# A graph, attention and expert layer on one core: residual rows added by TensorE, sorts and loads moved, last tile in halves

## The chip, the core and the metric

The kernel runs on one core of a Trainium2 chip. The metric is the device time of one execution in microseconds (us); all times below are in us unless marked ns. The engines are named as in the profile: PE is TensorE (PEld its weight loads), DVE is VectorE, ACT is ScalarE, POOL is GpSimd, SP is SyncE, which here only issues DMAs.

## The reference

The input is 1250 rows x of 512 columns and some 21,000 edges sorted by destination. The layer is, shortened:

```python
xn  = layernorm(x)
# graph part: normalized rows gathered along the edges, averaged per node
h    = layernorm(xn) * gamma + beta
mean = segment_sum(h[src], dst) / max(count, 1)
gnn  = relu(mean @ W_l.T + b_l + h @ W_r.T) + xn
# linear attention, 16 heads, on the same xn
q, k, v = relu(xn Wq), relu(xn Wk), xn Wv
mix  = (q (k^T v) / (q (k^T 1) + eps)) @ proj.T + proj_b
x1   = x + gnn + mix
# product-key experts on y = layernorm(x1): 8 heads, two halves of 256 keys each
s0, s1 = scores of each half;  top 16 of each;  top 16 of the sums of pairs
w   = softmax(the 16 sums);   index = ix0 + ix1          # below 512
out = x1 + sum over heads and picks of  w * gelu(y . down[index]) * up[index]
```

## The kernel before

The 1250 rows are ten tiles of 125. A first phase (to about 110 us) normalizes all rows, makes the products with W_l and W_r and keeps them in DRAM: R_kept (`h @ W_r + b_l`), x_kept (`x + xn + proj_b`), and planes, the W_l product in three bf16 parts. A second phase builds the attention state, and q_kept. Then one loop per engine runs over the tiles as a software pipeline; every engine has its own written order, and semaphores tie them together. `iteration(i, p, n, n2, m, m2)` works on five tiles at once: the experts of tile i are picked and weighed, tile p = i-1 gets its output, the scores of tile n = i+1 are made, tile n2 = i+2 gets its projection and its normalized row sum, the neighbours of tile m = i+3 are summed, and those of m2 = i+4 begin to be gathered. Where such a tile doesn't exist the part is left out, so iterations 7, 8 and 9 are shorter. A prologue does the same for the first tiles and makes the scores of tile 0.

What each engine does in an iteration, in its own order:

- TensorE: `expert_weights(p)`, 63 small matmuls of two one-hots (line 1453, up to `W_ps`); `project(n2)` (line 1325); `body`: query products (1352), transposes (1376), scores (1387, two heads at a time), query norms (1396), neighbour sums by one-hot (1241, 1244), the inner products with the experts (1409) and the output product of tile p with an identity product for x1 (1460, 1461); then the transposes of weights and indices (1510, 1511), the first queries of n2 and the spread of the denominators (1343).
- VectorE: `sort_scores` of heads 1 to 7 of tile i (lines 949 to 961; two rounds of top 8 over both halves), with `apply_weights(p)` (1077, 1081) after the first and `onehots(m)` (884) after that; `sum_up(n2)` (917 to 926: x1 and its mean and variance); `pair_and_weigh` (codes at 976, pair sums at 986, sorts of 50 pairs, an exclusive-or of position and index codes at 1006 and 1009, minima, softmax), then head 0 of the next tile, the norms (972), the one-hots of indices and weights (1055, 1059, 1063), `add_neighbours(m)` (892 to 900) and `attend(m)` (910).
- ScalarE: evictions and activations: affine (630), normalization (622), squares (615), score evictions (640), the projection's eviction (599), `normalize_rows` (609), `spread_codes` (656, 657: index codes copied out 16 and 8 times for the exclusive-or), exponentials (667), the output's eviction (663).
- GpSimd: reciprocal roots (366), squares (443), `index_sums` (457), and the gathers of neighbour rows: 18 indirect DMAs a tile (404) in three groups.
- SP's queue, in order, per iteration: `load_rows` (R_kept into Rm, x_kept into xm), `load_queries`, `store_tile`.

What the change touches, as it stands: `add_neighbours` makes `gnn = sums / count + Rm` (897) and then `max(gnn, 0) + xm` (900); `sum_up` adds the evicted projection to that (917). `onehots` begins with three loads of bounds into registers (877 to 879) and loops over three groups (880 to 884). The expert weights of a tile wait for `onehot3`, which VectorE raises once, after the last product of line 1063.

Of the kernel before, what the change touches and what calls it, by code (L numbers as in the profile page):

```python
# [6 lines left out]
def build(nc, x, src_cols, dst_cols, dst_rows, w_first, w_proj, w_ffn, e_up, cols_in, b_l, proj_b, bq, keys, out):  # L7
# [42 lines left out]
    with ctx:  # L50
# [198 lines left out]
        def _(sp):  # L249
# [31 lines left out]
            def load_rows(m):  # L281
                sp.wait_ge(mean_out, m + 1)
                sp.dma_start(Rm, R_kept[ds(m * T, T), :]).then_inc(rx_loaded, 16)
                sp.dma_start(xm, x_kept[ds(m * T, T), :]).then_inc(rx_loaded, 16)
# [47 lines left out]
        def _(pool):  # L332
# [161 lines left out]
            def iteration(i, p, n, n2, m, m2):  # L494
# [11 lines left out]
                if n is not None:  # L506
                    squares(n, 1)
                    stats(n, 3)
                if n2 is not None:
                    inverse_deviation(n2)  # L510
                if p is not None:
                    index_sums(i)
# [14 lines left out]
        def _(act):  # L527
# [141 lines left out]
            def scores(n, cur, p, m, n2):  # L669
# [19 lines left out]
                if n2 is not None:  # L689
                    normalize_rows(n2)  # L690
                if p is None and cur is not None:
                    exponentials(cur)
                if p is not None:
                    spread_codes(cur, 0)
                    spread_codes(cur, 1)
                scores_out(n, 2, cur)
# [65 lines left out]
        def _(dve):  # L762
# [113 lines left out]
            def onehots(m):  # L876
                first = dve.value_load(bounds[0:1, 0, ds(m, 1)], min_val=0, max_val=NC)
                groups = dve.value_load(bounds[0:1, 1, ds(m, 1)], min_val=0, max_val=GROUPS_MAX)
                before = dve.value_load(bounds[0:1, 2, ds(m, 1)], min_val=0, max_val=GROUPS_MAX * NT)
# [10 lines left out]
            def add_neighbours(m, need, done, out=gnn):  # L890
# [6 lines left out]
                k = done(nc.vector.scalar_tensor_tensor(out=gnn, in0=gnn, scalar=cnt[:, 1:2], in1=Rm, op0=ALU.mult,  # L897
                                                        op1=ALU.add))
                need(k)
# [13 lines left out]
            def sum_up(m, need, done):  # L913
# [3 lines left out]
                nc.vector.tensor_tensor(tile, tile if m < 3 else gnn.unsqueeze(1), projS.unsqueeze(1), ALU.add)\  # L917
                    .then_inc(x1_ready, 1)
# [55 lines left out]
            def pair_and_weigh(i, n, n2, ahead):  # L974
                dve.wait_ge(topk_done, i * H + H)
                nc.vector.tensor_tensor(topif, topi, place_code[:, :, :].unsqueeze(2).to_broadcast([T, 2, H, TK]),
                                        ALU.add).then_inc(topif_ready, 1)
                dve.wait_ge(nrstd_ready, i + 1)
# [58 lines left out]
                if n is not None:  # L1037
                    sort_scores(n, 0)
# [19 lines left out]
                for a in range(2):  # L1058
                    nc.vector.tensor_tensor(Lh[:, a, :, :], lo16[:, a, :].unsqueeze(1).to_broadcast([128, LO, 64]),
                                            iotaL, ALU.is_equal)  # L1060
                    if a == 0:
                        need(k_h)
                    last = nc.vector.tensor_tensor(Hh[:, a, :, :, :], Hh[:, 2, :, :, :],
                                                   (wh16, wl16)[a].unsqueeze(1).to_broadcast([128, HI, 2, 64]), ALU.mult)
# [5 lines left out]
            def apply_weights(p):  # L1070
# [3 lines left out]
                for a in range(2):  # L1074
                    c = min(HP, T - HP * a)
                    for g in range(2):
                        k = done(nc.vector.tensor_reduce(  # L1077
                            GT[64 * g:64 * g + 64, :, HP * a:HP * a + c],
                            W_out[64 * a:64 * a + 64, 0:c, :, a, :, g].rearrange("p t s j -> p j t s"), AX.X, ALU.add))
# [84 lines left out]
            def iteration(i, p, n, n2, m, m2):  # L1164
                if p is None:
                    onehots(m)
                for h in range(1, H):
                    if p is not None:
                        sort_scores(i, h)
                    if p is not None and h == (1 if m is not None else 2):  # L1170
                        apply_weights(p)
                        if m is not None:
                            onehots(m)
# [4 lines left out]
                pair_and_weigh(i, n, n2, m)  # L1178
# [9 lines left out]
        def _(pe):  # L1188
# [132 lines left out]
            def project(m, bank=7):  # L1321
                pe.wait_ge(pin_ready, m + 2)
                pe.wait_ge(proj_out, m + 1)
                for g in range(4):
                    last = nc.tensor.matmul(ps[0:T, bank, :], pin[:, g, :], projT[:, g, :], start=(g == 0),  # L1325
                                            stop=(g == 3))
# [86 lines left out]
            def body(n, cur, p, m, n2):  # L1413
# [21 lines left out]
                scores(n, 2)  # L1435
# [139 lines left out]
```

## Time and profile before

| | |
|---|---|
| three timed runs | 992.18, 996.6, 999.45; median 996.6 |
| the profiled execution | 991.32 |
| its span, first to last instruction | 989.5 |
| mean granted TensorE clock, 1 is 2.4 GHz | 0.91 |
| PE busy | 842.9 (85%), 4021 instructions |
| DVE busy | 749.5 (76%), 2708 instructions |
| ACT busy | 305.0 (31%), 685 instructions |
| POOL busy | 410.8 (42%), 547 instructions |

All times in the rows further down are from the profiled execution; 1.8 us of it lie outside the span. A timeline row is: start, duration, engine, line, operation, tiles, and in brackets the idle time before it and what ended that. The chain of waits is the work that ended last, followed back from the last instruction. Releasers are inferred from semaphores; "issue" means that the profile shows nothing that the engine waited for.

### The profile page before, as it was taken

How to read it: one execution, taken by the hardware profiler on the slowest of the kernel's cores; microseconds unless marked ns; L12 is line 12 of the kernel's file. 1: busy time of each engine (PE TensorE's matmuls, PEld its weight loads, DVE VectorE, ACT ScalarE, POOL GpSimd, SP SyncE). 2: the span in 40 equal slices, each digit the busy share in tenths (PEclk: the TensorE clock that was granted, in tenths of full speed). 3: DMA queues.
4: the chain of work that ended last, by engine and by line, in shares of the span. 5: the costliest groups of instructions: out<-in, count | busy, mean ns of one | idle time of the engine just before them, and what ended most of it. 6: DMA issues, size and time to landing. Idle time of an engine off the chain costs nothing.

```text
span 989.5 us, 14300 instructions
## 1 busy us (share of the span) xinstructions
PE 842.9 (85%) x4021; PEld 509.7 (52%) x4051; DVE 749.5 (76%) x2708; ACT 305.0 (31%) x685; POOL 410.8 (42%) x547
## 2 busy tenths in 40 slices
PE   1999989999989989989989989989899897893405
PEld 1444544565647465556555646655555565562203
DVE  4887272010348846999999999999999999999992
ACT  1233000010135351362262442523622634334020
POOL 3554255354041466445455554654454522221010
PEclk9999989999998899998997998989979988796656
DMA  9733656465630043434334334434343200000000
GB/s 218 256 129 127 216 190 202 138 203 188 206 125 12 1 146 113 145 118 121 114 97 127 107 101 140 154 100 145 118 124 110 97 1 12 1 11 1 11 0 11
DMA packets 30017, 109.67 MB, mean 111 GB/s; under 512 B 4056, under 2 KB 7500, under 8 KB 28532
## 3 DMA queue, kind: packets, MB, share of 16 engines
q0 software_dynamic: 14400, 70.79, 22.8%
q1 hardware_dynamic: 14494, 37.09, 11.5%
q10 hardware_dynamic: 1046, 0.87, 0.4%
q8 instruction: 34, 0.56, 0.2%
q14 instruction: 43, 0.35, 0.1%
HBM read 94.65 MB, written 14.08 MB: 110 GB/s over the span
## 4 chain that ended last, share of the span: by engine, by line
PE 40%; DVE 35%; issue 11%; DMA 5%; POOL 5%; ACT 1%; DVEq 1%; POOLq 1%; ACTq 0%
PE ps L1213 9%; PE ps L1352 7%; DVE arena L954 5%; DVE side L953 5%; PE ps L1453 4%; DVE side L949 4%; DVE side L958 4%; PE ps L1244 4%; DVE side L961 4%; PE ps L1299 3%; DMA arena<-planes,islot 3%; PE ps L1279 3%; POOL arena L404 3%; DVE GT L1077 2%; PE ps L1325 1%
## 5 line engine op out<-in xcount | busy, mean ns | idle before, releaser
L404 POOL DMA_INDIRECT arena<-planes,islot x180 | 192.4, 1069 | 98.7 <-issue 45.8
L1352 PE MATMUL ps<-wbig,yT 128*125 128x512 f32 x320 | 150.3, 614 | 1.4 <-ACT yT L603 1.4
L1244 PE MATMUL ps<-arena 128*128 128x512 bf16 x510 | 124.1, 377 | 2.2
L1352 PEld LDWEIGHTS ps<-wbig,yT 128*125 128x125 f32 x320 | 60.9, 196 | 70.9 <-issue 68.6
L1387 PE MATMUL ps<-knT,side 128*125 128x256 f32 x320 | 81.4, 400 | 12.3 <-ACT side L630 12.3
L1453 PE MATMUL ps<-arena 128*128 128x32 f16 x630 | 61.9, 287 | 24.4 <-issue 16.6
L1387 PEld LDWEIGHTS ps<-knT,side 128*125 128x125 f32 x320 | 61.2, 197 | 28.8 <-ACT side L630 14.6
L1453 PEld LDWEIGHTS ps<-arena 128*128 128x128 f16 x630 | 60.9, 235 | 26.9 <-issue 18.6
L1213 PE MATMUL ps<-wbig,arena 128*125 128x512 f32 x160 | 72.1, 603 | 2.7 <-ACT arena L544 1.6
L640 ACT ACTIVATE arena<-ps 125x512 f32<-125x512 f32 x80 | 46.1, 593 | 89.1 <-PE ps L1387 88.8
L884 DVE TENSOR_TENSOR arena<-iotaN,ecol 128x768 f16 x30 | 27.3, 955 | 60.3 <-PE ps L1244 46.0
L443 POOL TENSOR_TENSOR side<-side 128x500 f32<-128x500 f32 x40 | 43.3, 1083 | 66.4 <-ACT side L630 65.9
L953 DVE FIND_INDEX8 side<-side,arena 125x8 uint32<-125x256 f32 x160 | 67.1, 419 | 0.0
L954 DVE MATCH_REPLACE8 arena<-side,arena 125x256 f32<-125x256 f32 x160 | 65.6, 410 | 0.0
L961 DVE FIND_INDEX8 side<-side,arena 125x8 uint32<-125x256 f32 x160 | 65.1, 419 | 0.0
L366 POOL TENSOR_TENSOR side<-side,arena 125x16 f32<-125x16 f32 x10 | 29.3, 2934 | 77.0 <-DVE side L972 77.0
L366 POOL TENSOR_TENSOR rs<-rs,arena 125x2 f32<-125x2 f32 (+1 forms) x60 | 40.3, 672 | 49.0 <-DVE rs L815 36.9
L630 ACT ACTIVATE side<-ps,cols 128x250 f32<-128x250 f32 x80 | 40.4, 558 | 65.5 <-PE ps L1376 65.4
L949 DVE MAX8 side<-arena 125x8 f32<-125x256 f32 x160 | 59.1, 411 | 1.1 <-ACT arena L640 1.1
L958 DVE MAX8 side<-arena 125x8 f32<-125x256 f32 x160 | 59.6, 414 | 0.0
L1244 PEld LDWEIGHTS ps<-arena 128*128 x540 | 39.5, 96 | 36.1 <-issue 1.7
L436 POOL TENSOR_SCALAR rs<-side 125x2 f32<-125x2 f32 x40 | 11.2, 279 | 108.9 <-ACT arena L615 108.7
(227 smaller groups left out, 1601.7 us busy)
## 6 DMA issues: line engine op xcount, KB each, us to landing
wbig<-in_w_ffn SPq DMA_DIRECT2D x5, 1024.0 KB, 11.4
wbig<-in_w_first SPq DMA_DIRECT2D x4, 1024.0 KB, 17.9
planes<-arena SPq DMA_DIRECT2D x10, 375.0 KB
arena<-planes,islot POOLq DMA_INDIRECT x180, 4.6
x_kept<-arena SPq DMA_DIRECT2D x10, 250.0 KB
arena<-R_kept SPq DMA_DIRECT2D x10, 250.0 KB
arena<-x_kept SPq DMA_DIRECT2D x10, 250.0 KB
arena<-q_kept SPq DMA_DIRECT2D x10, 250.0 KB, 13.0
```

The costliest lines, as they stand in the source:

```text
L366: nc.gpsimd.tensor_tensor(ap, ap, minus_half[0:ap.shape[0], 0:ap.shape[1]], ALU.pow).then_inc(ready, 1)
L404: nc.gpsimd.indirect_dma_start(rows[:, u, :], None, planes[:, :], bass.IndirectOffsetOnAxis(ap=islot[:, s, u:u + 1], axis=0)).then_inc(row ...
L949: k = [done(nc.vector.max(v[:, 0:8], x)) for x, v, p in pairs]
L953: nc.vector.max_index(p[:, 0:8], v[:, 0:8], x)
L954: k2.append(done(nc.vector.match_replace(x, v[:, 0:8], x, LOWEST)))
L958: k.append(done(nc.vector.max(v[:, 8:16], x)))
L961: last = nc.vector.max_index(p[:, 8:16], v[:, 8:16], x)
L1213: last = nc.tensor.matmul(ps[0:T, bank, :], lhs[:, k, :], w[:, k, :], start=(k == 0), stop=(k == KC - 1))
L1244: last = nc.tensor.matmul(ps[:, 7, :], d_ap, rows[:, u, D * j:D * j + D], start=False, stop=False, skip_group_check=True)
L1352: nc.tensor.matmul(ps[0:T, j % 2, :], yT[:, k, :], WqT[:, j, k, :], start=(k == 0), stop=False)
L1387: last = nc.tensor.matmul(ps[0:T, 3 + h, NK * f:NK * f + NK], vT[:, f, h, :], knT[:, f, :], start=True, stop=True)
L1453: last = nc.tensor.matmul(ps[:, 3 + q // 16, 32 * (q % 16):32 * (q % 16) + 32], Lh_flat[:, q::64], Hh[:, 0:2, :, :, q].rearrange("p s q a ...
```

## The change

It has six parts. (1) From tile 3 on, the rows of x_kept are no longer added by VectorE: `project` adds them on TensorE with an identity matmul behind its four products, `add_neighbours` ends after line 897, and `sum_up` applies the relu and adds the projection in one instruction. The load of xm then waits for the projection before it, which reads xm. (2) The three bounds are loaded while a product of line 1059 runs, for the next iteration's `onehots`. (3) After tile 0, heads 0 to 3 of tile 1 are sorted, not head 0 alone. (4) The codes for `index_sums` are made ahead of `sum_up`; GpSimd does `index_sums` ahead of the reciprocal root for `sum_up`, and ScalarE's `normalize_rows` moves behind the first two `spread_codes`. (5) In `body` the last transposes of queries go ahead of the third query norms. (6) For the last tile the one-hots, the expert weights and their reduction are done in two halves.

```diff
                 sp.dma_start(Rm, R_kept[ds(m * T, T), :]).then_inc(rx_loaded, 16)
+                if m > 3:
+                    sp.wait_ge(proj_ready, m)
                 sp.dma_start(xm, x_kept[ds(m * T, T), :]).then_inc(rx_loaded, 16)
...
                     stats(n, 3)
+                if p is not None:
+                    index_sums(i)
                 if n2 is not None:
                     inverse_deviation(n2)
-                if p is not None:
-                    index_sums(i)
                 if n is not None:
...
                 normalize(n, 3)
-                if n2 is not None:
-                    normalize_rows(n2)
                 if p is None and cur is not None:
...
                     spread_codes(cur, 1)
+                if n2 is not None:
+                    normalize_rows(n2)
                 scores_out(n, 2, cur)
...
 
-            def onehots(m):
-                first = dve.value_load(bounds[0:1, 0, ds(m, 1)], min_val=0, max_val=NC)
-                groups = dve.value_load(bounds[0:1, 1, ds(m, 1)], min_val=0, max_val=GROUPS_MAX)
-                before = dve.value_load(bounds[0:1, 2, ds(m, 1)], min_val=0, max_val=GROUPS_MAX * NT)
+            def load_bounds(m):
+                return (dve.value_load(bounds[0:1, 0, ds(m, 1)], min_val=0, max_val=NC),
+                        dve.value_load(bounds[0:1, 1, ds(m, 1)], min_val=0, max_val=GROUPS_MAX),
+                        dve.value_load(bounds[0:1, 2, ds(m, 1)], min_val=0, max_val=GROUPS_MAX * NT))
+
+            def onehots(m, loaded=None):
+                first, groups, before = loaded or load_bounds(m)
                 with dve.Fori(0, groups) as n:
...
                 dve.wait_ge(rx_loaded, m * 32 + 32)
-                k = done(nc.vector.scalar_tensor_tensor(out=gnn, in0=gnn, scalar=cnt[:, 1:2], in1=Rm, op0=ALU.mult,
-                                                        op1=ALU.add))
-                need(k)
+                last = nc.vector.scalar_tensor_tensor(out=gnn, in0=gnn, scalar=cnt[:, 1:2], in1=Rm, op0=ALU.mult,
+                                                      op1=ALU.add)
+                if m >= 3:
+                    last.then_inc(mean_out, 1)
+                    return
+                need(done(last))
                 nc.vector.scalar_tensor_tensor(out=out, in0=gnn, scalar=0.0, in1=xm, op0=ALU.max, op1=ALU.add)\
...
                 tile = x1[:, ds(m % 3, 1), :]
-                nc.vector.tensor_tensor(tile, tile if m < 3 else gnn.unsqueeze(1), projS.unsqueeze(1), ALU.add)\
-                    .then_inc(x1_ready, 1)
+                if m < 3:
+                    nc.vector.tensor_tensor(tile, tile, projS.unsqueeze(1), ALU.add).then_inc(x1_ready, 1)
+                else:
+                    nc.vector.scalar_tensor_tensor(out=tile, in0=gnn.unsqueeze(1), scalar=0.0, in1=projS.unsqueeze(1),
+                                                   op0=ALU.max, op1=ALU.add).then_inc(x1_ready, 1)
                 dve.wait_ge(x1_ready, m + 2)
...
 
-            def pair_and_weigh(i, n, n2, ahead):
+            held = [None]
+
+            def place_codes(i):
                 dve.wait_ge(topk_done, i * H + H)
...
                                         ALU.add).then_inc(topif_ready, 1)
+
+            def pair_and_weigh(i, n, n2, ahead, following):
                 dve.wait_ge(nrstd_ready, i + 1)
...
                 if n is not None:
-                    sort_scores(n, 0)
+                    for h in range(4 if i == 0 else 1):
+                        sort_scores(n, h)
                     norms_out(n)
...
                 need(k)
-                for a in range(2):
-                    nc.vector.tensor_tensor(Lh[:, a, :, :], lo16[:, a, :].unsqueeze(1).to_broadcast([128, LO, 64]),
-                                            iotaL, ALU.is_equal)
-                    if a == 0:
-                        need(k_h)
-                    last = nc.vector.tensor_tensor(Hh[:, a, :, :, :], Hh[:, 2, :, :, :],
-                                                   (wh16, wl16)[a].unsqueeze(1).to_broadcast([128, HI, 2, 64]), ALU.mult)
+                for t0, t1 in ((0, 64),) if n is not None else ((0, 32), (32, 64)):
+                    for a in range(2):
+                        nc.vector.tensor_tensor(Lh[:, a, :, t0:t1],
+                                                lo16[:, a, t0:t1].unsqueeze(1).to_broadcast([128, LO, t1 - t0]),
+                                                iotaL[:, :, t0:t1], ALU.is_equal)
+                        if a == 0:
+                            need(k_h)
+                        elif following is not None:
+                            held[0] = load_bounds(following)
+                        last = nc.vector.tensor_tensor(
+                            Hh[:, a, :, :, t0:t1], Hh[:, 2, :, :, t0:t1],
+                            (wh16, wl16)[a][:, :, t0:t1].unsqueeze(1).to_broadcast([128, HI, 2, t1 - t0]), ALU.mult)
+                    if t1 < 64:
+                        last.then_inc(onehot3, 1)
                 last.then_inc(onehot3, 1)
...
                 gelu = gelu2[:, p % 2, :].rearrange("p (j t) -> p j t", t=T)
-                for a in range(2):
-                    c = min(HP, T - HP * a)
-                    for g in range(2):
-                        k = done(nc.vector.tensor_reduce(
-                            GT[64 * g:64 * g + 64, :, HP * a:HP * a + c],
-                            W_out[64 * a:64 * a + 64, 0:c, :, a, :, g].rearrange("p t s j -> p j t s"), AX.X, ALU.add))
+                for half in range(2 if p == NT - 1 else 1):
+                    if half:
+                        dve.wait_ge(W_ps, p + 2)
+                    for a in range(2):
+                        q0, q1 = 32 * half, min(HP, T - HP * a) if half or p < NT - 1 else 32
+                        for g in range(2):
+                            k = done(nc.vector.tensor_reduce(
+                                GT[64 * g:64 * g + 64, :, HP * a + q0:HP * a + q1],
+                                W_out[64 * a:64 * a + 64, q0:q1, :, a, :, g].rearrange("p t s j -> p j t s"), AX.X,
+                                ALU.add))
                 need(k)
...
                     onehots(m)
-                for h in range(1, H):
+                for h in range(4 if i == 1 else 1, H):
                     if p is not None:
                         sort_scores(i, h)
-                    if p is not None and h == (1 if m is not None else 2):
+                    if p is not None and h == (4 if i == 1 else 1 if m is not None else 2):
                         apply_weights(p)
                         if m is not None:
-                            onehots(m)
+                            onehots(m, held[0])
+                place_codes(i)
                 if n2 is not None:
...
                     sum_up(n2, need, done)
-                pair_and_weigh(i, n, n2, m)
+                pair_and_weigh(i, n, n2, m, m2)
                 clear_steps(count[0])
...
                     last = nc.tensor.matmul(ps[0:T, bank, :], pin[:, g, :], projT[:, g, :], start=(g == 0),
-                                            stop=(g == 3))
+                                            stop=(g == 3 and m < 3))
+                if m >= 3:
+                    pe.wait_ge(rx_loaded, m * 32 + 32)
+                    last = nc.tensor.matmul(ps[0:T, bank, :], ident[0:T, 0:T], xm, start=False, stop=True)
                 last.then_inc(proj_ready, 1)
...
                 scores(n, 2)
+                transpose_queries(n, 3)
                 query_norms(n, 2)
-                transpose_queries(n, 3)
                 scores(n, 3)
...
                 for q in range(HP):
+                    if p == NT - 1 and q == 32:
+                        last.then_inc(W_ps, 1)
+                        pe.wait_ge(onehot3, p + 2)
                     last = nc.tensor.matmul(ps[:, 3 + q // 16, 32 * (q % 16):32 * (q % 16) + 32], Lh_flat[:, q::64],
```


## Rows read from the trace of the kernel before

**Rows 1.** Windows E to E: us; busy (count) of PE, PEld, DVE, ACT, POOL; clock

```profile
592.10:660.10 68.00, 63.55 (x325) 38.99 (x329) 65.05 (x251) 26.18 (x60) 35.83 (x48) 0.92 0.39 120
...
796.00:857.00 61.00, 51.11 (x237) 34.24 (x237) 60.09 (x246) 25.47 (x58) 15.84 (x27) 0.86 0.02 5
```

**Rows 2.** Timeline of VectorE: start, us, instruction, idle before it and releaser

```profile
624.64 0.73 DVE L949 MAX8 side<-arena 125x8 f32<-125x256 f32 x2
...
628.31 0.67 DVE L917 TENSOR_TENSOR x<-arena 125x512 f32<-125x512 f32 x1
...
659.29 0.68 DVE L1063 TENSOR_TENSOR arena<-arena,side 128x1024 f16<-128x1024 f16 x1
...
661.07 0.71 DVE L900 SCALAR_TENSOR_TENSOR arena<-arena 125x512 f32<-125x512 f32 x1
...
666.28 2.80 DVE L1077 TENSOR_REDUCE GT<-ps 64x252 f32<-64x504 f32 x4 [0.18 <-PE ps L1453]
...
671.62 0.96 DVE L884 TENSOR_TENSOR arena<-iotaN,ecol 128x768 f16 x1 [1.83 <-issue]
```

**Rows 3.** Chain of waits, same boundary one tile earlier: start, us, what (DVEq: VectorE's sequencer)

```profile
601.55 0.20 DVEq L877
...
603.10 0.04 DVEq L880
```

**Rows 4.** Timeline of TensorE, iteration 4 and the next E

```profile
634.26 1.89 PE L1387 MATMUL ps<-knT,side 128*125 128x256 f32 x8
...
638.51 1.99 PE L1387 MATMUL ps<-knT,side 128*125 128x256 f32 x8 [1.10 <-ACT side L630]
...
660.08 6.17 PE L1453 MATMUL ps<-arena 128*128 128x32 f16 x63 [0.84 <-issue]
```

**Rows 5.** Timeline of ScalarE, iterations 1, 4 and 6

```profile
435.73 0.60 ACT L657 ACTIVATE arena<-side 125x480 int16<-125x480 f32 x1
...
636.00 1.06 ACT L640 ACTIVATE arena<-ps 125x512 f32<-125x512 f32 x2
637.45 1.01 ACT L630 ACTIVATE side<-ps,cols 128x250 f32<-128x250 f32 x2 [0.38 <-PE ps L1376]
...
776.29 0.59 ACT L657 ACTIVATE arena<-side 125x480 int16<-125x480 f32 x1
```

**Rows 6.** Timeline of VectorE, second exclusive-or of iterations 1 and 6

```profile
437.12 0.65 DVE L1006 TENSOR_TENSOR arena<-arena,side 125x960 int16<-125x960 int16 x1
...
776.92 0.66 DVE L1006 TENSOR_TENSOR arena<-arena,side 125x960 int16<-125x960 int16 x1
```

**Rows 7.** Timeline of TensorE, the projections of iterations 6 and 7

```profile
734.03 6.53 PE L1325 MATMUL ps<-projT,pin 128*125 128x512 f32 x8
...
802.05 4.96 PE L1325 MATMUL ps<-projT,pin 128*125 128x512 f32 x8
```

**Rows 8.** Chain of waits, first tile and last tile

```profile
315.94 3.25 PE ps L1387 x8
...
322.27 5.92 PE ps L1352 x8
...
328.41 3.43 PE ps L1352 x8
...
977.73 5.87 PE ps L1460 x8
983.60 0.88 PE ps L1461 x2
```

**Rows 9.** Window of 2 us in the first tile, columns as in rows 1

```profile
316.00:318.00 2.00, 2.00 (x6) 1.67 (x7) 2.00 (x10) 0.49 (x1) 0.99 (x1) 0.64 0.00 0
```

**Rows 10.** Timeline of VectorE, iteration 0

```profile
379.68 0.17 DVE L972 TENSOR_SCALAR side<-ps 125x16 f32<-125x16 f32 x1 [10.74 <-PE ps L1396]
```

**Rows 11.** Timeline of VectorE, last tile

```profile
962.17 2.28 DVE L1059 TENSOR_TENSOR arena<-side,arena 128x4096 f16<-128x4096 f16 x1
...
974.16 2.79 DVE L1077 TENSOR_REDUCE GT<-ps 64x252 f32<-64x504 f32 x4 [6.31 <-PE ps L1453]
```

## The prediction, made before the changed kernel ran

> **What bounds the kernel now.** I read the page first: VectorE is 76% busy, TensorE 85%, and the tenths show nine of ten slices full on both from iteration 1 on. Then I cut the span at the starts of the 63 expert-weight matmuls (line 1453; call such a start E), which divide it into one piece per tile [rows 1]: iterations 1 to 6 take 68.0 us each, with VectorE busy for 65.05 and TensorE for 63.55; iteration 7 takes 61.0 with VectorE busy for 60.09. Two engines that full can each be the bound, so the next view is VectorE's timeline across one E [rows 2]. One sort of a head costs 628.31 - 624.64 = 3.67. The last one-hot product ends at 659.97 and E is at 660.08 [rows 2, 4]: the matmuls wait for the one-hot, and the profile's word "issue" there hides it. VectorE then works until 666.1, waits 0.18 for the expert weights, reduces them, and stands idle 1.83 before the one-hots of line 884. The chain of waits shows what that hole is [rows 3]: the three loads of bounds begin at 601.55 and the loop at 603.10, so 1.55 is loading. In sum VectorE is a closed ring with E in it.
>
> A second ring lies close beside it. From E TensorE runs without a gap through projection, queries, scores; it first stands idle before the last scores of the tile, 1.10, for ScalarE's affine step [rows 4]. Behind these steps ScalarE spreads the index codes, and its last spread must be done before VectorE's second exclusive-or (line 1006). In iteration 1 it ends at 435.73 + 0.60 = 436.33, against 437.12: 0.79 to spare; in iteration 6 at 776.88 against 776.92: 0.04 [rows 5, 6]. The six shrink steadily, mean 0.38. From that exclusive-or to the next E VectorE has nothing to wait for. So the codes are the second bound, 0.4 behind the first.
>
> The reason that the spare time shrinks is TensorE's clock. After E the projection starts at 1.2 GHz; in iteration 6 it took 6.53, in iteration 7, where the clock was back at 2.4 GHz sooner, 4.96 [rows 7]. All that follows E on TensorE moves with it.
>
> **The change part by part.** The sum is made against the profiled execution, 991.3 (span 989.5); the median of the three timed runs lies 5.3 higher, and I carry microseconds over to it unchanged.
>
> *Bounds under a one-hot.* The loads move under the 2.2 us of line 1059. They free 1.55 of VectorE in iterations 1 to 6, between 1.3 (loop setup left) and 1.83.
>
> *Residual to TensorE.* Line 900 goes: 0.71, start to start 0.62 [rows 2]. But it stands between E and the wait for the expert weights, which end at E + 6.2 whatever VectorE does: in iterations 1 to 6 the 0.62 becomes a longer wait and gains 0. In iteration 7 two sorts stand ahead of that wait, and it counts. The sum that starts the new tile becomes the two-operation form, 0.71 for 0.67 [rows 2]: +0.04. TensorE gets one 512-column identity product per projection; the same product costs 0.88 in the output step [rows 8], 1.7 if it fell wholly at half clock, 0 if it stood before a wait (it doesn't). It lies right behind E, ahead of everything that leads to the codes.
>
> *Row loads.* The load of the input rows now waits for the previous projection, and behind it on SP's queue wait the load of queries and the store of a tile. These leave about 10 us later, some 40 us ahead of their users (denominators, the next projection): 0.
>
> *Codes ahead of the residual sum.* The index sums on GpSimd start about 2 us sooner against VectorE, the deviation and the normalized rows later, with over 10 us until they are transposed. The first wait for topk_done is no longer covered by the sum: +0.1 on VectorE. ScalarE's first two spreads no longer wait for GpSimd. Gathers for the last groups start somewhat sooner; TensorE's waits for them shrink, but E waits for VectorE: 0.
>
> *Transposes ahead of norms.* They take up to 1.10 of idle time out of TensorE [rows 4]. For the last two spreads: scores of the fifth and sixth head end 0.88 later; the second of the two evictions had nearly 0.4 to spare against them (636.15, against 636.00 plus half of 1.06), ScalarE another 0.38 before the affine step [rows 4, 5]. So the spreads end about 0.2 later after E, between 0 and 0.88.
>
> *The two rings together.* VectorE's own ring becomes 68.0 - 1.55 + 0.04 + 0.1 = 66.6. The ring of the codes becomes 68.0 - 0.38 + 0.2 = 67.8 on average, and wins: VectorE waits over 1 us at its second exclusive-or instead of at the bounds. Gain 0.2 an iteration, 1.2 in six. At the ends: with the clock back as in iteration 7 (1.57 earlier [rows 7]) VectorE's ring decides, 1.4 an iteration, 8.2; with it always as in iteration 6, -0.2 each, about -1. With the full 0.88 behind the codes, -0.5 each, -3.
>
> *Iteration 7* gains 0.62 - 0.04 - 0.1, rounded 0.4; it is VectorE's throughout [rows 1].
>
> *The first tile.* The swap acts there too, on the chain that ended last [rows 8]. The scores at 315.94 stand behind the same gap as in rows 4, 1.10; some 0.35 of it stays, because ScalarE must first end its eviction, so they start 0.75 sooner. More is in the clock: it fell at about 316.6 [rows 9], just behind that gap, so that the scores took 3.25 and the queries 5.92, against 1.99 and 3.43 at full clock [rows 4, 8]. If the clock falls all the same, the gain is 0.75; if it stays up, 0.75 + 1.25 + 2.49 = 4.5. With the scores moved up, most of them run before 316.6, and the queries would begin about 2 sooner. I take those 2, and 0.9 for a shorter cold stretch: 2.9. The Trainium skill has it that TensorE's default state is throttled and that activity releases it (TensorE: Matmul & The Clock Gate, Part 1). By that rule, and the trace agrees in that the fall follows a gap, the clock would stay up with the gap filled, this term would be 4.5 and the sum 9.8.
>
> *Early first sorts.* VectorE stands idle 10.74 in iteration 0 until the norms [rows 10]; three sorts are 11.0, so they are hidden but for 0.3, and that has slack before E. They shorten VectorE's iteration 1 by 11, but there the codes decide, which no sort precedes on TensorE: 0.
>
> *Last tile in halves.* One-hots start at 962.17; the reductions, which stood idle 6.31 for the matmuls, start at 974.16, so E is 967.9, and take 2.79 [rows 11]; the matmuls take 6.2 [rows 4]. By size (line 1059: 2.28 for 4096, line 1063: 0.68 for 1024, so 0.15 fixed) a half is ready at 965.2 and the second at 968.2. Matmuls: 965.2 to 968.4, then to 971.45. The first four half reductions run meanwhile; the second four, about 0.42 each, end at 973.25 instead of 976.95: 3.7 sooner. If halves cost nothing extra: 4.0; if each cost as much as a whole: 2.5 later than now. The rows of smaller shapes are near the first. The output product behind took 5.87 [rows 8], partly at half clock; the clock could make that 3.4 to 6.9.
>
> Sum: 1.2 + 0.4 + 2.9 + 3.7 = 8.2, so 983.1 for an execution like the profiled one, and 996.6 - 8.2 = 988.4 as a median.
>
> **The rivals.** *VectorE's ring decides after all.* For it: VectorE is the fuller engine in every iteration; against it: 0.04 to 0.79 of spare time for the codes. It needs the clock back early, or an added product that is hidden. Then six iterations give 8.2 instead of 1.2: 981.4. *The clock falls inside the iterations.* TensorE gets new holes, above all ahead of E, where it waits for VectorE held by the codes. A fall as in the first tile costs 1.25 + 2.49 = 3.7 each [rows 8]; two such falls cancel the gain but for 1, the third makes the kernel slower, one in each of six iterations gives 988.4 + 22 = 1011. Against it: the 1.10 of idle time in each iteration [rows 4] brought no fall. *The edits cancel.* The clock falls in the first tile as before, half instructions cost nearly whole ones, the codes come 0.88 later: 0.75 + 0.4 - 3 + 0, so 998.
>
> **How the numbers follow.** Forecast 0.56, VectorE's ring 0.25, cancelling 0.14, falling clock 0.05. The runs before spread by 7 us, and about 1%, 10 us, is what a measurement can tell from no change. The forecast alone spans 984 to 993 with its terms' bounds; with VectorE's ring below and part of the cancelling case above, the range is 981 to 996. Over 10 us faster: all but a little of VectorE's ring, and a quarter of the forecast: 0.38. Slower by 1%: most of the falling clock, 0.04. Between: 0.58.
>
> **What would show it.** The idle 1.83 before line 884 shrinks to about 0.3, and a wait of about 1 us for ScalarE's spread appears at the second exclusive-or in iterations 2 to 6 (over 10 us in iteration 1, ahead of the first spreads); the wait for the expert weights grows to 0.8. E to E is 67 to 68. If it is 66.6 with no wait for codes, the second ring was misjudged. The first tile's queries start near 320 instead of 322.3, and the last tile's output product 11.8, not 15.6, after its first one-hot of line 1059. I am wrong most easily in the clock: each microsecond at half rate behind E is half a microsecond on the codes.

## The result, and where it came from

| | before | changed | ratio, 95% interval |
|---|---|---|---|
| median of 20 runs each | 996.58 | 992.09 | 0.9965 (0.9949 to 0.9981) |
| a second time, 29 and 12 runs | 993.72 | 990.90 | 0.9973 (0.9942 to 1.0003) |

So the change gives 3.5 (1.9 to 5.1) by the ratio, 4.5 by the two medians of the first row, where 8.2 was forecast: less than half by the ratio. The profiled execution of the changed kernel has a span of 987.2 against 989.5. Four pieces show where the forecast missed. The first starts at the last product of the attention state (line 1470 before, 1504 after), ahead of all that is changed; "again" is a second trace of the changed kernel.

| piece | before | changed | again | gained | forecast |
|---|---|---|---|---|---|
| that product to the first E | 124.31 | 126.09 | 126.20 | -1.8, -1.9 | 2.9 |
| iterations 1 to 6 | 407.79 | 408.39 | 408.98 | -0.6, -1.2 | 1.2 |
| iterations 7 and 8 | 117.82 | 117.14 | 116.88 | 0.7, 0.9 | 0.4 |
| ninth E to the end of the span | 75.66 | 72.14 | 71.82 | 3.5, 3.8 | 3.7 |

The end does what was forecast. The first tile and the six iterations gain nothing.

The -1.8 of the first piece cannot be laid to the change. It stands ahead of the first scores, at a projection that the change leaves as it is; before first, then changed:

```profile
269.67 3.67 PE L1325 MATMUL ps<-projT,pin 128*125 128x512 f32 x8 [0.97 <-ACT projT L715]
```

```profile
269.21 5.37 PE L1353 MATMUL ps<-projT,pin 128*125 128x512 f32 x8 [0.97 <-ACT projT L717]
```

The granted clock was 0.50 from 270.2 to 273.6 in the changed kernel's trace and 1.00 in the other. Run 6 below, the kernel before with one part of the change, has 5.37 there too, and runs 7 to 9, kernels close to the changed one, have 3.67. From the first scores to the first E it is 90.13 against 90.14: of the forecast 2.9, 0 came.

**Iterations.** The windows that answer [rows 1], with the same columns:

```profile
593.30:661.40 68.10, 64.56 (x328) 39.33 (x330) 64.38 (x250) 26.09 (x60) 35.76 (x48) 0.95 0.38 120
797.90:858.30 60.40, 51.01 (x240) 33.48 (x240) 59.55 (x244) 25.82 (x59) 16.22 (x27) 0.86 0.02 5
```

VectorE lost 0.7 of work and TensorE gained 1.0; the length is the same. VectorE's timeline at the same boundary as in [rows 2], and its second exclusive-or one iteration on ([rows 6]):

```profile
660.50 0.68 DVE L1083 TENSOR_TENSOR arena<-arena,side 128x1024 f16<-128x1024 f16 x1
...
667.64 2.80 DVE L1103 TENSOR_REDUCE GT<-ps 64x252 f32<-64x504 f32 x4 [1.10 <-PE ps L1487]
...
671.07 2.70 DVE L889 TENSOR_TENSOR arena<-iotaN,ecol 128x768 f16 x3
...
710.49 0.66 DVE L1021 TENSOR_TENSOR arena<-arena,side 125x960 int16<-125x960 int16 x1 [1.86 <-ACT arena L659]
```

The 1.83 ahead of the one-hots is gone, the wait for the expert weights is 1.10, and VectorE waits 1.86 for the codes, much as forecast. The codes end 48.71 behind E on average over iterations 1 to 6, 48.48 before: 0.23 later, where 0.2 was forecast (48.48 again in the second trace). With the 19.1 that followed in iteration 6 before, that makes 67.8; measured are 68.06, and 68.16 in the second trace. The rest is on TensorE (rows as in [rows 4, 7]):

```profile
661.38 6.22 PE L1487 MATMUL ps<-arena 128*128 128x32 f16 x63
667.43 6.41 PE L1353 MATMUL ps<-projT,pin 128*125 128x512 f32 x8
673.68 1.02 PE L1357 MATMUL ps<-arena,ident 125*125 125x512 f32 x2
...
715.67 0.17 PE L1269 MATMUL ps<-onesb,arena 128*128 128x1 bf16 x1 [0.43 <-DMA arena<-planes,islot]
...
728.14 1.15 PE L1374 MATMUL ps<-arena 16*128 16x125 f32 x8
729.39 6.22 PE L1487 MATMUL ps<-arena 128*128 128x32 f16 x63
```

Before, each E stood behind 0.46 to 0.85 of idle time on TensorE. Now there is no bracket: TensorE's queue itself ends within 0.1 of E in all six iterations, and in five of them the last one-hot product ends 0.15 to 0.35 ahead of E where it ended 0.1 ahead. TensorE's last waits of the iteration are for gathers (the last of them at 715.67), but for 0.27 for ScalarE. And VectorE, which by the prediction waits for nothing between its second exclusive-or and E, now waits for TensorE's last query norms, 0.54, 0.44 and 0.34 in iterations 1, 2 and 6 and not at all before; the first of these:

```profile
449.22 0.17 DVE L983 TENSOR_SCALAR side<-ps 125x16 f32<-125x16 f32 x1 [0.54 <-PE ps L1427]
```

GpSimd's timeline shows why the gathers are late, first in the changed kernel, then the same place before:

```profile
701.71 0.19 POOL L431 TENSOR_TENSOR x1mean<-x1mean,x1rstd 125x1 f32<-125x1 f32 x1
702.46 1.02 POOL L445 TENSOR_TENSOR side<-side 128x500 f32<-128x500 f32 x1 [0.56 <-ACT side L632]
704.71 0.19 POOL L401 COPY islot<-arena 128x6 uint32 x1 [1.23 <-issue]
705.80 1.10 POOL L406 DMA_INDIRECT arena<-planes,islot  x1 [0.90 <-POOL islot L401]
...
712.27 0.96 POOL L406 DMA_INDIRECT arena<-planes,islot  x1 [0.30 <-issue]
```

```profile
701.61 1.02 POOL L443 TENSOR_TENSOR side<-side 128x500 f32<-128x500 f32 x1
702.58 0.19 POOL L399 COPY islot<-arena 128x6 uint32 x1
703.67 1.10 POOL L404 DMA_INDIRECT arena<-planes,islot  x1 [0.90 <-POOL islot L399]
```

Before, the third squares (line 443) came right behind the index sums, and the bounds for the last six gathers were loaded unseen while GpSimd computed. Now the index sums end 1.8 sooner after E, the squares wait for ScalarE's normalization, which waits for TensorE's transposes, which stand behind the identity product; and the loads of bounds, 1.23, stand open behind them. First gather: 43.59 behind E before (703.67 - 660.08), 44.42 now (705.80 - 661.38).

**First tile.** TensorE in the changed kernel, then one row of before for the last of them:

```profile
321.56 5.28 PE L1383 MATMUL ps<-wbig,yT 128*125 128x512 f32 x8 [1.81 <-ACT yT L605]
...
330.91 3.70 PE L1353 MATMUL ps<-projT,pin 128*125 128x512 f32 x8 [0.20 <-DVE side L983]
...
354.29 1.03 PE L1427 MATMUL ps<-ones,side 128*125 128x1 f32 x8 [2.75 <-POOL side L445]
```

```profile
354.59 1.03 PE L1396 MATMUL ps<-ones,side 128*125 128x1 f32 x8 [2.17 <-POOL side L443]
```

Counted from the first scores (298.09 and 299.42), the queries of [rows 8] begin 22.14 behind, not 24.18: the 2 that were forecast. Then the third projection waits for VectorE's norms, behind its eight sorts, and stands at 31.49 instead of 33.81. Behind that the wait for GpSimd's squares is 2.75, not 2.17, and the clock falls right behind it (columns as in [rows 9]; before, it was 1.00 there):

```profile
355.00:360.00 5.00, 4.80 (x21) 2.11 (x23) 4.57 (x9) 0.20 (x1) 1.64 (x3) 0.66 0.14 58
```

From the third projection to E: 56.33 before, 58.64 now. All of the gain is given back: 0.6 at the wait, the rest behind it. Where the clock did not fall there, in runs 1 and 7, the first E stands 88.45 and 88.67 behind the first scores.

**Last tile.** The rows that answer [rows 11] and the output product of [rows 8]:

```profile
963.37 1.22 DVE L1076 TENSOR_TENSOR arena<-side,arena 128x2048 f16<-128x2048 f16 x1
964.51 0.42 DVE L1083 TENSOR_TENSOR arena<-arena,side 128x512 f16<-128x512 f16 x1
...
969.77 1.78 DVE L1103 TENSOR_REDUCE GT<-ps 64x128 f32<-64x256 f32 x4 [0.44 <-PE ps L1487]
972.72 1.73 DVE L1103 TENSOR_REDUCE GT<-ps 64x124 f32<-64x248 f32 x4 [1.16 <-PE ps L1487]
```

```profile
975.22 6.13 PE L1494 MATMUL ps<-up,GT 128*125 128x512 f32 x8 [2.54 <-DVE GT L1108]
```

The output product starts 975.22 - 963.37 = 11.85 behind the first one-hot of the halves; 11.8 was forecast, 15.6 was before.

### The profile page after: what moved, and what is told of

It is laid out like the page before. It is cut to its first block, busy times and chain, and to the rows that moved or that the text cites. A ratio compares the mean times of both kernels' runs of the same rounds, so it can differ in the third digit from the quotient of the medians.

```text
span 987.2 us, 14329 instructions
## 1 busy us (share of the span) xinstructions
PE 848.8 (86%) x4035; PEld 510.6 (52%) x4065; DVE 748.2 (76%) x2709; ACT 304.4 (31%) x685; POOL 413.3 (42%) x547
## 4 chain that ended last, share of the span: by engine, by line
PE 55%; DVE 17%; issue 10%; POOL 7%; DMA 6%; POOLq 2%; ACT 2%; ACTq 0%; DVEq 0%
PE ps L1383 11%; PE ps L1241 9%; PE ps L1272 6%; PE ps L1353 5%; PE ps L1487 5%; DMA arena<-planes,islot 4%; POOL arena L406 3%; PE ps L1327 3%; PE ps L1494 3%; PE ps L1307 3%; PE ps L1418 2%; DVE arena L965 2%; DVE side L964 2%; DVE side L960 2%; DVE side L969 2%
## 5 line engine op out<-in xcount | busy, mean ns | idle before, releaser
L1418 PE MATMUL ps<-knT,side 128*125 128x256 f32 x320 | 78.4, 389 | 7.9 <-ACT side L632 7.9
L1241 PE MATMUL ps<-wbig,arena 128*125 128x512 f32 x160 | 75.3, 624 | 4.7 <-issue 3.1
L445 POOL TENSOR_TENSOR side<-side 128x500 f32<-128x500 f32 x40 | 41.0, 1025 | 76.7 <-ACT side L632 76.2
L964 DVE FIND_INDEX8 side<-side,arena 125x8 uint32<-125x256 f32 x160 | 67.1, 419 | 0.0
```

The costliest lines, as they stand in the source:

```text
L964: nc.vector.max_index(p[:, 0:8], v[:, 0:8], x)
L1241: last = nc.tensor.matmul(ps[0:T, bank, :], lhs[:, k, :], w[:, k, :], start=(k == 0), stop=(k == KC - 1))
L1418: last = nc.tensor.matmul(ps[0:T, 3 + h, NK * f:NK * f + NK], vT[:, f, h, :], knT[:, f, :], start=True, stop=True)
```

## The experiments

A ring is a chain of steps that leads from one E to the next; the longest sets the time of an iteration, and the others have slack. The theory: TensorE and GpSimd form a third ring with E in it (E, projection, identity product, transposes, ScalarE, squares, bounds, gathers, sums, queries, E), as long as the other two. The rivals: the codes alone; VectorE alone. Times are medians of 6 or 12 runs, the ratio is to the kernel before on the same chip; what is said of iterations comes from one traced execution of each.

**1. Rows back on VectorE.** The changed kernel with `add_neighbours`, `sum_up` and the load of xm as before, and:

```diff
-                if m >= 3:
-                    pe.wait_ge(rx_loaded, m * 32 + 32)
-                    last = nc.tensor.matmul(ps[0:T, bank, :], ident[0:T, 0:T], xm, start=False, stop=True)
```

> The changed kernel, with only the residual rows taken back to VectorE (no identity product, line 900 as before). In iterations 1 to 6 the changed kernel took 68.06 from E to E against 67.97 before, and the last product ahead of E on TensorE ended 0.06 behind E's start where it ended 0.46 to 0.85 ahead of it before. Theory of a third ring (E, projection and identity product, query transposes, ScalarE's normalization, GpSimd's squares, its reload of bounds, six gathers, TensorE's sums, E): without the product's 0.88 the squares start 0.56 sooner (that is what they now wait for ScalarE), the gathers too, so E to E about 67.5, 3.4 less in six iterations. Rival that the codes alone decide: they come 0.88 sooner, E to E about 67.0 to 67.2 with TensorE idle ahead of E. Rival that the product is covered: E to E stays 68.0. Of the whole: some 3 to 6 below the changed kernel's 992.

982.28, ratio 0.9896 (0.9854 to 0.9938). Iterations 1 to 6: 401.64, 6.8 less than the changed kernel, where 3.4 was expected. In four of the six E to E is 67.1 to 67.9 with TensorE's queue ending at E and the bounds still 1.22 open behind the squares: the third ring. In the other two the gathers start at 42.08 behind E, and they take 65.7 and 65.8, less than the 66.6 that VectorE's ring was put at. The product was not covered, and it cost more than its 0.88: 1.1 each.

**2. Bounds of the gathers kept as well.**

```diff
             def gather_rest(m):
-                first, groups, before = bounds_of(m)
+                first, groups, before = kept[0] or bounds_of(m)
```

> As the run without the identity product, and GpSimd's third group of gathers uses the bounds that the second group loaded, where it loads them again 1.2 behind the squares now. Theory of the third ring: its gathers start another 1 sooner, so that ring falls to about 66.5 and the codes decide: E to E 67.0, 3 less in six iterations than without the held bounds, 6 less than the changed kernel. Rival that codes decide already: no difference between the two runs. The whole would be 985 to 988, below both kernels.

986.12, ratio 0.9923 (0.9895 to 0.9950). Four iterations take 65.65 to 66.68 with TensorE idle 0.07 to 1.08 ahead of E: the ring goes through that reload, and VectorE or the codes decide again. Two take 70.26 and 69.83. The windows of the first of these two show why:

```profile
511.00:515.00 4.00, 2.06 (x12) 0.61 (x11) 3.83 (x8) 2.00 (x3) 0.83 (x1) 1.00 0.50 167
515.00:525.00 10.00, 10.00 (x31) 5.69 (x30) 8.56 (x29) 1.79 (x5) 4.08 (x2) 0.51 0.01 2
```

TensorE, half idle for the last gathers, loses its clock, and the transposes and queries up to E run at half rate: 4.6 more than in the iteration of 65.65. The falling clock was a rival of the prediction; here it is. Against the changed kernel's mean of 68.06 the four are 1.4 to 2.4 shorter, the two 2.2 and 1.8 longer. All six take 405.5, 3.9 more than in run 1, where 3 less was expected; the traced execution was the slowest of its twelve, 992.11.

**3. The swap alone**, on the kernel before:

```diff
+                transpose_queries(n, 3)
                 query_norms(n, 2)
-                transpose_queries(n, 3)
```

> The kernel before, with only the transposes ahead of the third query norms. The prediction's step: in the first tile the chain to the first E is 2.9 shorter (0.75 at the last scores, 2 from a clock that falls later); in iterations 1 to 6 the codes come sooner but VectorE's own ring, 68.0, decides: 0. Rival, from the trace of the changed kernel, where the first queries did come 2.7 sooner against the first scores and E no sooner: what is gained is lost behind, at GpSimd's squares and gathers and in a fall of the clock there, so first tile 0 and the whole within 1 of before.

992.62, ratio 0.9983 (0.9958 to 1.0008). Iterations 407.79, as before. In this trace the clock stayed up, the queries took 3.70, and nothing followed from it but a longer wait for VectorE's sorts:

```profile
323.31 3.70 PE L1352 MATMUL ps<-wbig,yT 128*125 128x512 f32 x8 [1.81 <-ACT yT L603]
...
332.66 0.69 PE L1325 MATMUL ps<-projT,pin 128*125 128x512 f32 x1 [1.78 <-DVE side L972]
```

332.66 is again 31.48 behind the first scores. All ten traces of kernels with the swap have 31.48 or 31.49; six of them lost the clock at the queries and four did not. First scores to first E: 88.03 here, 2.1 less than in the trace of before, but only 0.2 less than in run 4, which has the old order.

**4. The halves alone**, on the kernel before (the last part of the diff above).

> The kernel before, with only the last tile's one-hots, expert weights and reductions in halves. The prediction's step: 3.7 sooner, with nothing changed ahead of it. Rival, that the changed kernel's shorter end (3.5 from the start of the ninth E to the end of the span) comes from the shift of the tile before: under 2.

989.98, ratio 0.9956 (0.9925 to 0.9988); ninth E to the end 71.83 against 75.66. That is as much as the whole change gains; whether it is more, the intervals do not tell. Iterations 411.27, 3.5 more than before in the same code; the last section shows from what. The first scores to the first E took 88.24 here, in the same order of work as before with its 90.14, and 90.07 in run 6: the term for the first tile was read from an execution that lost its clock for longer than another does.

**5. The changed kernel again.**

> The changed kernel again, for a second look at how much its pieces vary from one execution to the next: start of the first scores to the first E, which took 90.13 in its first trace with the clock down at 320 and 355, and 88.0 to 89.4 in three other kernels with the same order there; and E to E, 68.06 on average. If the loss of the first tile's 2.9 belongs to the order of the work, 90 again; if it is where the clock happened to fall, 88 to 89. E to E: 68.0 to 68.2 by the theory of the third ring, with TensorE's queue ending at E.

The numbers stand in the tables above; 90.35 from the first scores to the first E, the same wait of 2.74 for the squares and a fall behind it. TensorE's queue ends at E in all six iterations.

**6. The rows on TensorE alone**, on the kernel before (the first part of the diff above).

> The kernel before, with only the residual rows added by TensorE. The ring of the codes: they ended 48.48 behind E on average and come 0.88 later, and 19.10 follow, so E to E about 68.4 to 68.5, with a wait of some 0.5 at the second exclusive-or, and the whole 3 slower than before. Rival, that the product is covered by the idle time of TensorE and its 0.62 off VectorE counts: E to E 67.4 to 68.0. Rival of the third ring alone: gathers start behind GpSimd's index sums here, not behind the squares, so that ring is no longer than before.

994.74, ratio 1.0018 (0.9993 to 1.0042): no gain. Iterations 409.84, 68.31 each, 0.34 more than before; the codes end 49.00 behind E, 0.52 later where 0.88 was expected, and the second exclusive-or starts within 0.06 of their end. The last gathers start 43.6 to 43.7 behind E, as before. Two iterations, 68.94 and 68.53, end with TensorE's queue at E; in the other four 0.48 to 1.10 is left ahead of it. Iteration 7 gains 1.0.

**7. Bounds of the one-hots loaded late again**, in the changed kernel.

```diff
-                            onehots(m, held[0])
+                            onehots(m)
```

> The changed kernel, with the bounds loaded ahead of the one-hots again as before. Theory of the third ring with the codes beside it: VectorE's 1.55 come out of its waits at the second exclusive-or (1.19 to 1.88), so E to E 68.0 to 68.4 and the whole within 2 of the changed kernel. Rival, that VectorE's own ring decides: 1.5 in each iteration, 9 slower.

989.88, ratio 0.9962 (0.9939 to 0.9986). Iterations 408.36 against 408.39; VectorE's wait at the second exclusive-or is 0 to 0.22 from iteration 2 on. The 1.55 that VectorE was freed of was exchanged for waiting. VectorE's ring does not decide in the changed kernel.

**8. The fastest by its median: as 2, with half of the inner products behind the last scores.**

```diff
                 scores(n, 3)
+                inner_blocks(2, 4)
                 if m is not None:
                     sum_rest(m)
```

> The kernel without identity product and with GpSimd's bounds held, and half of the inner products with the experts (1.86) moved behind the last scores, to stand where TensorE waits for the gathers. In that kernel the clock fell to 0.50 in iterations 2 and 5, right behind a stretch in which TensorE was half idle for the gathers, and these two took 70.26 and 69.83 where the others took 65.7 to 66.7. If the hole lets the clock fall: no iteration over 67.5, the six together about 399, the whole 980 to 982. If the clock falls for another reason, or the work moved makes new holes ahead of the scores: one or two iterations of 70 again, 985 or more.

980.38 (978.24 to 982.93), ratio 0.9858 (0.9819 to 0.9897). Iterations 397.68: none over 67.03, the shortest 65.53. The clock still fell for shorter stretches in three of the six, 45 to 46 behind E and so ahead of the last sums, where it fell behind them in run 2; in the first of the three TensorE still waits 0.34 for a gather after it. That the hole caused the falls of run 2 is therefore not shown, nor what part of the gain comes from shorter falls and what from their place.

**9. The changed kernel with the bounds of the gathers kept**, product and all.

> The changed kernel, identity product and all, with GpSimd's third group of gathers on the bounds that the second group loaded. Theory of the third ring (through GpSimd's reload of 1.2 behind the squares): its gathers start at 43.2 to 43.4 behind E instead of 43.7 to 44.4, TensorE's queue ends 0.3 to 1 ahead of E again, and the codes decide: E to E 67.7 to 67.9, the whole 1 to 2 below the changed kernel, unless the clock falls behind a longer wait for gathers (4 to 5 for each such iteration). Rival, that the ring does not go through that reload: E to E 68.1 and TensorE's queue still ends at E.

984.46, ratio 0.9894 (0.9857 to 0.9931). The index copy follows the squares without a gap, and E stands behind idle time again:

```profile
499.71 1.02 POOL L447 TENSOR_TENSOR side<-side 128x500 f32<-128x500 f32 x1 [0.25 <-ACT side L634]
500.68 0.19 POOL L401 COPY islot<-arena 128x6 uint32 x1
```

```profile
526.59 6.20 PE L1489 MATMUL ps<-arena 128*128 128x32 f16 x63 [0.86 <-issue]
```

TensorE's queue ends 0.49 to 0.92 ahead of E in all six. Iterations 405.45: four of 67.8 to 68.0, which is the codes' ring, and two of 66.7 and 67.2. By its time it gains more than these iterations explain; the traced execution was the slowest of its six, 988.06.

**10. Early sorts undone**, in the changed kernel.

> The changed kernel with only head 0 of tile 1 sorted early, as before. The prediction's step: 0, since in iteration 1 other rings than VectorE's decide; its first wait for codes (3.65) goes, E to E of iteration 1 stays 67.2 to 68.2. Rival, that the 11 count: iteration 1 longer by some 4 to 7.

990.85, ratio 0.9959 (0.9933 to 0.9984); iteration 1 67.28, iterations 409.47, first piece 126.35. The step's 0 holds.

**11. Swap undone**, in the changed kernel.

> The changed kernel with the third query norms ahead of the transposes again. By the two traces of before and of the swap alone the codes come 0.4 later without it, so E to E 68.1 to 68.5, up to 2 in six iterations. First tile: its third projection starts 33.8 behind the first scores instead of 31.49 if the clock falls there, 32 if it hardly does; the first E 88.2 to 90.1 behind the first scores, where the changed kernel has 90.1 and 90.4: a gain of 0 to 2. Whole: within 2 of the changed kernel. By the prediction's step it would be 3 slower from the first tile alone.

992.15, ratio 0.9980 (0.9950 to 1.0010); iterations 408.84, first scores to first E 88.98, third projection at 32.01. Nothing is lost that can be measured.

**12. Rows on TensorE in the fastest kernel.**

> The kernel with the inner products split and GpSimd's bounds held, and the residual rows back on TensorE: the fastest kernel so far plus the identity product. That kernel took 397.7 for iterations 1 to 6 (66.3 each). If the product stands on the ring of the codes whatever else is filled or shortened: 0.88 in each of the six where codes or TensorE decide, E to E 67.0 to 67.3, and about 1 back in iteration 7, so the whole 3 to 5 slower than that kernel, 984 to 986. Rival, that with TensorE's other waits gone the product costs nothing: 980.

983.54, ratio 0.9892 (0.9842 to 0.9942). Iterations 405.61 against 397.68, 1.3 each and so more than the product's length; one of them, 69.04, lost its clock at 703 to 711. The other five, 67.3 on average, are 1.0 above that kernel's mean.

## Why the prediction was wrong, by its steps

**Failed: "Gathers for the last groups start somewhat sooner; TensorE's waits for them shrink, but E waits for VectorE: 0."** They start up to 0.8 later, and E waits for TensorE. The prediction had two rings, and read the 0.84 ahead of E [rows 4] only as TensorE's wait for the one-hot. It was also the slack of a third ring. Two things went into it: the 0.88 of product, and the 1.2 of bounds that the earlier index sums laid open behind the squares, for which the prediction has no term. The product alone (run 6) leaves slack in four of six iterations, the open bounds alone (run 1) in none, and with the bounds kept (run 9) 0.49 to 0.92 is there again. No run undoes the earlier index sums alone; that they laid the bounds open rests on the timelines. Run 7 shows that VectorE's ring does not decide. Because of the third ring iterations 1 to 6 give -0.6, not 1.2.

**Failed: the first tile's 2.9.** Its 2 at the queries came, and at the third projection the chain was still 2.3 ahead (31.49 for 33.81). The rest of the chain gave it back: a wait for GpSimd's squares that is 0.6 longer, and a fall of the clock behind it, where the prediction had nothing. More than 2.3 could not come, as VectorE's sorts hold the third projection at 31.48, whatever the clock did at the queries. The Trainium skill's sentence that activity releases the throttle (TensorE: Matmul & The Clock Gate, Part 1) led to 4.5 here; with the gap down from 1.10 to 0.39 the clock still fell at the queries in six of ten traces, behind the 1.26 to 1.81 of idle time that remain ahead of them, and where it did not fall TensorE only waited longer. So 4.5 was out of reach. And 2.9 was measured against one execution's fall: with the old order the first E stands 90.14, 90.07, 88.24 and 88.98 behind the first scores (before, runs 6, 4 and 11), with the new order 88.03 to 90.50 (ten traces). What the order is worth there does not show through the clock.

**Right.** The codes 0.2 later (0.23 and, in the second trace, 0). The 1.55 of bounds swallowed by the wait for codes (run 7). Early sorts 0 (run 10). The halves, 3.7 (3.5 and 3.8, and run 4). Off in size: iteration 7 gains 0.65 and 0.91, not 0.4; the wait for the expert weights grows to 1.0 to 1.3, not 0.8; in iteration 1 VectorE waits 3.17 and 3.65 at its two exclusive-ors, 6.8 together and not over 10.

**The rivals.** VectorE's ring did not decide in the changed kernel. Its 66.6 was about 1 too long: with the other rings open (runs 1, 2 and 8) iterations of 65.5 to 65.9 appear, in which VectorE waits 0.5 or less in all. (And 1.4 an iteration is 8.4 in six, where the prediction has 8.2.) A fall of the clock inside iterations 1 to 6, away from the one right behind each E, did not come in the first trace of the changed kernel and came once in the second (784.6 to 788.0, in an iteration of 67.95). Runs 1, 2, 4, 6, 8, 11 and 12 have such falls as well. Three longer ones of runs 2 and 12 go with iterations of 69.0 to 70.3; with the others no iteration is over 68.94. The prediction's 3.7 for each was taken from a long one (316.5 to 326.8). The edits nearly cancel except for the halves: the third rival with other terms.

What stays open is what sets off a fall of the clock. Behind the first tile's wait for GpSimd it fell in seven of nine traces with 2.64 to 2.75 of idle time, and in none of five with 2.12 to 2.41; in the iterations the idle time of runs 2 and 9 is about the same (2.8 to 3.5 in each), and of the two only run 2 shows falls away from E.

## What to carry to other kernels

For each engine that meets at a periodic point, write down by how much its queue ends ahead of that point: idle time there is the slack of that engine's own ring, and work put on it is free only up to that number. A step that is moved earlier on an in-order engine can uncover what ran in its shadow, as it did here with the 1.2 of register loads behind the squares. Before a term is taken from a clock fall in one trace, ask what the chain would wait for next if the fall were gone.

## What the hardware showed beyond that

VectorE and GpSimd slow each other down, and which of the two loses hangs on the order of single instructions. In iteration 2 the three one-hot instructions of line 884 and GpSimd's squares overlap; this is the kernel before, then run 4, whose work here is the same:

```profile
467.69 2.69 DVE L884 TENSOR_TENSOR arena<-iotaN,ecol 128x768 f16 x3 [1.80 <-issue]
469.71 1.55 POOL L443 TENSOR_TENSOR side<-side 128x500 f32<-128x500 f32 x1 [4.62 <-ACT side L630]
```

```profile
468.33 3.52 DVE L884 TENSOR_TENSOR arena<-iotaN,ecol 128x768 f16 x3 [1.82 <-issue]
469.72 1.31 POOL L443 TENSOR_TENSOR side<-side 128x500 f32<-128x500 f32 x1 [4.02 <-ACT side L630]
```

In the first the third one-hot instruction starts at 469.44, ahead of the squares, and the squares take 0.5 longer than their 1.02; in the second it starts at 470.07, behind them, and takes 1.77 for 0.95. In run 4 the four iterations with 3.52 take 68.7 to 68.8, the two with 2.70 take 68.0 and 68.2. The clock falls in those four as well, 46 to 47 behind E; but VectorE's second exclusive-or, which starts 49.6 to 49.7 behind E there without a wait, is 0.6 to 0.8 late by then. The Trainium skill says of the two engines' shared ports that issue order decides who blocks (SBUF — State Buffer, "Who interferes with whom"); these rows agree. One gather's issue of iteration 2 of the changed kernel took 1.60 instead of 0.95 (504.16) beside an exclusive-or of VectorE, and the six ended 0.7 later; that VectorE is the cause there is not shown.
